# Tanh behind the first sigmoid, later side products, a direct first pair, and image writes from another queue, in an attention block with sines

## Chip, cores and metric

One core of a Trainium2 chip runs the whole kernel. The metric is the device time of one launch in microseconds; the runs of the kernel before have a median of 3207.58 us (3207.07 to 3211.48).

## The reference

The input x has 16 rows (batch entries) of 512 tokens with 128 features. There are 16 heads of 8 features.

```
x = x + 0.5 * tanh(LN(x) @ W1 @ W2 @ W3 + bias)
q, k, v = LN(x) @ Wq.T + bq, ... @ Wk.T + bk, ... @ Wv.T + bv      # 16 heads of 8
sim = q k^T / sqrt(8) / (|temperature| + 0.1)                      # 512 x 512 per head
scores = sum over 5 frequencies f of alpha[h,f] * sin(2 pi sim / f + phi[h,f])
w = sigmoid(scores); w = w / (sum(w) + 1e-10)
y = (w v) @ Wo.T + bo
x = x + (LN(y) * gamma + beta)
x = x + 0.5 * tanh(LN(x) @ W1 @ W2 @ W3 + bias)
```

Five sines of 512 x 512 values for each of 16 heads in 16 rows are the bulk of the work.

## The kernel before

**Units.** A row is done in two halves of 8 heads. A half has 40 *tiles* (8 heads x 5 frequencies), each 128 partitions x 2048 values, and they are numbered m = 0 to 39. Two heads form a *pair*, ten tiles in the order f0 f0 f1 f1 ... f4 f4. A tile is four matmuls of 128 x 512, and three matmuls fill three banks of PSUM: a *set*. A half has 54 sets (the last two of two matmuls), and tile m begins at block 4m, that is in set 4m / 3. Two groups of banks alternate, so TensorE is at most two sets ahead of ScalarE.

**Chain of a half.** TensorE multiplies the angle operands `kt` and `qt` of a pair into PSUM (line 657). ScalarE takes the sine of each set into `sins`, a ring of six tiles (line 927). VectorE adds the sines of a head, scaled, into `acc` with one instruction per tile of f > 0 (line 1262): 32 additions a half. A tile's place in the ring comes free with its addition; a tile of f = 0 goes free with that of f = 1. When all 54 sets are done, ScalarE takes the tanh of one feed-forward (line 946 for the first, row b + 2, in the first half; line 940 for the second, row b - 1, in the second half) and then eight sigmoids (line 934). TensorE multiplies the results with the values (`attend`, line 665), and VectorE copies them out (line 1144). The angles of the first two sets of the next half are computed before that, so sines start again right behind the last sigmoid.

**Side work.** Rows are pipelined: during row b, the first feed-forward and the projections of row b + 2, and the output projection and the second feed-forward of row b - 1, are laid between the sets and tiles. On TensorE constants such as `X_FF_FROM` name the set from which a product is spread, one matmul a set: x transposed, its feed-forward, values, the heads' product; in the second half x1 transposed, x2 transposed, values, x2's feed-forward, keys, queries. On VectorE `first_half(m)` and `second_half(m)` name the tile ahead of which a copy or a normalisation is done. `wa` is the copy of transposed x, `hTa` that of x1 (line 1176), `hc` that of x2 (line 1192), `xk` and `xq` are keys and queries with their bias. Each is in one order with the sets or additions of its engine, so a late copy stops TensorE's angles too. Rows 1 to 13 carry all of this ("further"); rows 14 and 15 have no row b + 2 to prepare, so `wa`, `hTa`, keys and queries and the first tanh are missing there.

**Images.** Keys and queries are split into high and low parts by VectorE (`q_hi`, `q_lo`, `k_sp`; 14 steps counted by `b_step`), written to an image in DRAM (`q_image`, `k_image`; 9 transfers for each half of the heads, counted by `b_img`) and read back pair by pair, spread to the partitions that the angle product needs (`load_pair`, 6 transfers). There are two places for pairs: pair p + 2 is loaded when TensorE has read pair p. VectorE may split the next row only when both halves of the image have been written. All transfers, the image writes too, are issued by SyncE in one order: `next_pair(i, 1)`, the image of heads 0 to 7 of row i + 1, `next_pair(i, 2)` ..., `next_pair(i, 5)`, the image of heads 8 to 15, `next_pair(i, 6)`.

**POOL** computes the reciprocal roots of the layer norms (lines 851, 867, 869, 876) and adds beta to x1 (line 873).

**The start.** The first two rows' feed-forwards are done ahead of the loop. Their x1 lies in places of `acc` that row 0 needs, so VectorE waits at tile 10 of row 0 until both have been stored (`f_stx`). All of row 0's image goes through DRAM too.

```
dve.wait_ge(b_sin, sine_ready(b, half, m) + SET_CREDIT)     # addition m waits for its sine
act.wait_ge(b_fma, ... + max(slot_freed(m) for m in begun) + SINE_CREDIT)   # a sine waits for its place in the ring
```

Of the kernel before, what the change touches and what calls it, by code (L numbers as in the profile page):

```python
# [6 lines left out]
H, HD = 16, 8  # L7
# [42 lines left out]
def build(nc, x, Wq, bq, Wk, bk, Wv, bv, Wo, bo, alpha, phi, temperature, gamma, beta,  # L50
# [4 lines left out]
    with ctx:  # L55
# [169 lines left out]
        b_img = [sem(f"b_image_written_{part}") for part in range(HALVES)]  # L225
        b_cst = sem("b_image_constants_written")
        b_ld = [sem(f"b_pair_loaded_{slot}") for slot in range(2)]
        b_t = sem("b_angles_ready")
# [66 lines left out]
        PAIR_DMAS = 6  # L295
        LAST = B - 1
# [46 lines left out]
        def _(sp):  # L343
# [22 lines left out]
            def write_queries(n, part):  # L366
# [6 lines left out]
                for at, src in ((0, hi), (1, lo), (2, hi)):  # L373
                    sp.dma_start(q_d[heads, HD * at:HD * (at + 1)].rearrange("h r f l -> h r (f l)"), src).then_inc(b_img[part], 16)

            def write_keys(part, c):
# [3 lines left out]
                for at, n_k in ((0, 2 * c), (1, 2 * c), (2, 2 * c + 1)):  # L380
                    sp.dma_start(k_d[heads, c, HD * at:HD * (at + 1), :],  # L381
                                 k_sp[rows_p, n_k, :].bitcast(F32)).then_inc(b_img[part], 16)
# [22 lines left out]

            write_image(0, 0)
# [92 lines left out]
            def row(i, first, further, more, last):  # L499
# [24 lines left out]
                if first:  # L524
                    write_image(1, 0)
                next_pair(i, 4)
                next_pair(i, 5)
                if not last:

                    sp.wait_ge(b_ld[1], (i + 1) * PAIRS_HALF * PAIR_DMAS * 16)  # L530
                    alone(sp, "sync")
                    write_image(i + 1, 1)
# [24 lines left out]
        def _(pe):  # L557
# [76 lines left out]
            first_transposes(1, 4, 2)  # L634
# [6 lines left out]
            for t in range(TC):  # L641
                values(V_FIRST, 0, t)


            def angle_set(b, half, s):
# [3 lines left out]
                for i in range(SET_SIZES[s]):  # L649
# [5 lines left out]
                    if at % PAIR_BLOCKS == 0:  # L655
                        pe.wait_ge(b_ld[slot], (b * PAIRS_HALF + pair // 2 + 1) * PAIR_DMAS * 16)
# [15 lines left out]
            X_T_FROM, X_FF_FROM, V1_FROM, OUT_FROM = (set_of(m * BLOCKS) for m in (5, 13, 18, 29))  # L672
# [689 lines left out]
```

## Time and profile before

| | |
|---|---|
| median of 3 runs | 3207.58 us |
| profiled execution | 3212.0 us, span 3210.2 us |
| ScalarE (ACT) busy | 2945.4 us, 92% |
| VectorE (DVE) busy | 2754.2 us, 86% |
| TensorE (PE) busy | 2164.8 us, 67% |
| GpSimd (POOL) busy | 86.5 us, 3% |
| mean share of the 16 DMA engines | 40.8% |
| chain that ended last | ScalarE 57%, issue 21%, TensorE 12%, VectorE 7% |

The profiled execution's time is its span and 1.8 us around it. In the timelines a row merges neighbours of one kind: start, duration from the first one's start to the last one's end, and in brackets how long the engine was idle ahead of the group and what ended that.

### The profile page before, as it was taken

How to read it: one execution, taken by the hardware profiler on the slowest of the kernel's cores; microseconds unless marked ns; L12 is line 12 of the kernel's file. 1: busy time of each engine (PE TensorE's matmuls, PEld its weight loads, DVE VectorE, ACT ScalarE, POOL GpSimd, SP SyncE). 2: the span in 40 equal slices, each digit the busy share in tenths (PEclk: the TensorE clock that was granted, in tenths of full speed). 3: DMA queues.
4: the chain of work that ended last, by engine and by line, in shares of the span. 5: the costliest groups of instructions: out<-in, count | busy, mean ns of one | idle time of the engine just before them, and what ended most of it. 6: DMA issues, size and time to landing. Idle time of an engine off the chain costs nothing.

```text
span 3210.2 us, 30889 instructions
## 1 busy us (share of the span) xinstructions
PE 2164.8 (67%) x8193; PEld 1124.4 (35%) x8193; DVE 2754.2 (86%) x2413; ACT 2945.4 (92%) x2119; POOL 86.5 (3%) x77
## 2 busy tenths in 40 slices
PE   3677666776676766666766667666767666767664
PEld 2333333433333433333433334332334333333331
DVE  3988898988889888889888998889898888898785
ACT  1999999999999999999999999999999999999995
POOL 1000000000000000000000000000000000000000
PEclk7998898988999989899988989989889889999897
DMA  4443344434444433445334444344443334453320
GB/s 118 119 128 87 99 110 119 112 87 97 109 105 116 106 84 94 110 111 127 91 89 101 105 123 104 90 97 112 108 116 98 86 101 101 117 128 95 91 65 19
DMA packets 92951, 327.23 MB, mean 102 GB/s; under 512 B 23787, under 2 KB 24818, under 8 KB 70258
## 3 DMA queue, kind: packets, MB, share of 16 engines
q1 hardware_dynamic: 92914, 326.78, 40.8%
q8 instruction: 17, 0.28, 0.0%
q14 instruction: 20, 0.16, 0.0%
HBM read 219.23 MB, written 103.55 MB: 101 GB/s over the span
## 4 chain that ended last, share of the span: by engine, by line
ACT 57%; issue 21%; PE 12%; DVE 7%; SPq 1%; DMA 1%; ACTq 1%; DVEq 0%; POOL 0%; POOLq 0%
ACT sins L927 42%; ACT acc L934 12%; PE ps L657 6%; DVE acc L1262 5%; PE ps L665 4%; ACT L934 1%; PE ps L595 1%; PE ps L590 1%; SPq L381 1%; ACTq L925 1%; ACT L940 1%; ACT L946 1%; PE ps L586 0%; DMA kt<-k_image 0%; PE ps L601 0%
## 5 line engine op out<-in xcount | busy, mean ns | idle before, releaser
L927 ACT ACTIVATE sins<-ps 128x1536 f32<-128x1536 f32 (+1 forms) x1728 | 2314.1, 1503 | 156.8 <-PE ps L657 154.4
L657 PE MATMUL ps<-qt,kt 128*128 128x512 f32 x5120 | 1715.5, 447 | 617.4 <-ACT sins L927 502.1
L1262 DVE SCALAR_TENSOR_TENSOR acc<-acc,ratio,sins 128x2048 f32<-128x2048 f32 x768 | 1754.3, 2343 | 17.0 <-ACT sins L927 16.7
L657 PEld LDWEIGHTS ps<-qt,kt 128*128 128x128 f32 x5120 | 881.5, 198 | 1313.1 <-ACT sins L927 1089.8
L1262 DVE SCALAR_TENSOR_TENSOR acc<-sins,ratio 128x2048 f32<-128x2048 f32 x256 | 592.0, 2344 | 78.8 <-ACT sins L927 78.8
L665 PE MATMUL ps<-acc,v_s 128*32 128x512 f32 x2048 | 319.5, 744 | 267.7 <-ACT acc L934 267.3
L934 ACT ACTIVATE acc<-acc,alpha_s 128x2048 f32<-128x2048 f32 x256 | 488.1, 1989 | 0.4
L1144 DVE COPY o_sb<-ps 128x512 f32<-128x512 f32 x64 | 44.2, 691 | 248.3 <-ACT sins L927 172.8
L665 PEld LDWEIGHTS ps<-acc,v_s 128*32 128x32 f32 x2048 | 55.5, 120 | 521.4 <-ACT acc L934 403.1
L927 ACT ACT_TABLE_LOAD x32 | 41.1, 1283 | 43.3 <-PE ps L657 42.7
L869 POOL TENSOR_TENSOR rs<-var,mhalf 128x8 f32<-128x8 f32 x17 | 27.8, 1636 | 1701.0 <-DVE var L993 1701.0
L586 PE MATMUL ps<-cst,hc 128*128 128x128 f32 x64 | 24.9, 399 | 67.5 <-DVE hTa L1176 57.8
L590 PE MATMUL ps<-bias_r,ones_r 2*128 2x512 f32 x48 | 26.7, 556 | 55.3 <-DVE wa L1170 37.9
L1091 DVE SCALAR_TENSOR_TENSOR q_lo<-xq,s_f,q_hi 128x512 fp32r<-128x512 f32 x80 | 58.0, 741 | 0.0
L601 PE MATMUL ps<-hTa,wqk 128*128 128x256 f32 x120 | 40.7, 422 | 17.1 <-DVE xk L1073 17.0
L607 PEld LDWEIGHTS ps<-wvT,hT 128*128 128x128 f32 x256 | 47.9, 189 | 11.0
L867 POOL TENSOR_TENSOR rs_x<-var_x,mhalf 128x4 f32<-128x4 f32 x14 | 14.1, 1008 | 1325.9 <-DVE var_x L993 1325.9
L987 DVE TENSOR_SCALAR wa<-xa,mv_x,rs_x 128x128 f32<-128x128 f32 x56 | 15.5, 340 | 35.0 <-ACT sins L927 35.0
L607 PE MATMUL ps<-wvT,hT 128*128 128x64 f32 x256 | 41.9, 247 | 0.0
L934 ACT ACT_TABLE_LOAD x32 | 41.1, 1283 | 0.6
L940 ACT ACTIVATE hc<-ps 128x512 f32<-128x512 f32 x16 | 9.6, 597 | 33.8 <-PE ps L595 33.6
L586 PEld LDWEIGHTS ps<-cst,hc 128*128 128x128 f32 x64 | 12.7, 201 | 77.1 <-issue 63.1
(124 smaller groups left out, 719.7 us busy)
## 6 DMA issues: line engine op xcount, KB each, us to landing
qt<-q_image SPq DMA_DIRECT2D x512, 320.0 KB, 5.9
q_image<-q_hi SPq DMA_DIRECT2D x64, 640.0 KB
kt<-k_image SPq DMA_DIRECT2D x256, 128.0 KB, 6.8
k_image<-k_sp SPq DMA_DIRECT2D x192, 128.0 KB
q_image<-q_lo SPq DMA_DIRECT2D x32, 640.0 KB
oT_scratch<-o_sb SPq DMA_DIRECT2D x256, 16.0 KB
hc<-oT_scratch SPq DMA_DIRECT2D x16, 256.0 KB, 2.7
xc<-x_scratch SPq DMA_DIRECT2D x16, 256.0 KB, 2.7
```

Of the source, the lines that this page charges most:

```text
L586: return nc.tensor.transpose(ps[:, bank, P * t:P * (t + 1)], src[:, t, :], ident)
L590: nc.tensor.matmul(ps[:, bank, :], ones_r[:, :], bias_r[:, n:n + 1, :].to_broadcast([2, TC, P]), start=True, stop=False)
L601: mm = nc.tensor.matmul(ps[:, bank, cols], wqk[:, n, :], src[:, cols], start=True, stop=True)
L607: mm = nc.tensor.matmul(ps[:, bank, VH * t:VH * (t + 1)], hT[:, P * t:P * (t + 1)], wvT[:, VH * half:VH * (half + 1)], start=True, stop=True)
L657: mm = nc.tensor.matmul(ps[:, (s % SETS) * BANKS_SET + i, :], kt[:, slot, a, P * kb:P * (kb + 1)], qt[:, slot, f, :], start=True, stop=True)
L665: mm = nc.tensor.matmul(ps[R * g:R * (g + 1), bank, :], v_s[:, t, q * G + g, :], acc[:, (q % QPH) * G + g, L * t:L * (t + 1)], start=(t == ...
L927: act.activation(ring[:, at:at + hi - lo, :], ps[:, bank:bank + hi - lo, :], ACT.Sin, scale=-TWO_PI_DOWN).then_inc(b_sin, 1)
L934: act.activation(acc[:, u, :], acc[:, u, :], ACT.Sigmoid, scale=alpha_s[:, h, NF - 1:NF]).then_inc(b_sig, 1)
L940: act.activation(hc[:, :, :], by_token(BK_B), ACT.Tanh).then_inc(c_th, 1)
L1091: nc.vector.scalar_tensor_tensor(out=q_lo[:, f, :], in0=xq[:, :], scalar=s_f[:, f:f + 1], in1=q_hi[:, f, :].bitcast(F32), op0=ALU.mult, op ...
L1144: nc.vector.tensor_copy(o_sb[:, slot, :], ps[:, (BK_B, BK_A)[slot], :]).then_inc(b_o, 1)
L1262: ins = nc.vector.scalar_tensor_tensor(out=acc[:, unit, :], in0=before, scalar=ratio[:, h, f - 1:f], in1=sins[:, m % SINS, :], op0=ALU.mul ...
```

## The change

Five things are changed.

1. **Tanh.** Both tanh of a row stand behind the first of the eight sigmoids instead of ahead of them.
2. **Later products.** TensorE's side products start at later sets, and VectorE's copies stand at other tiles: copy and normalisation of the start at tile 1 instead of 2, `wa` at 7 instead of 10, `hTa` at 5 instead of 8, values at 20 instead of 18, keys at 27 instead of 25.
3. **Image writes** of rows 1 and on are issued by POOL, each at the place where its condition (a pair landed, the split done) lets it, in POOL's order with its reciprocal roots.
4. **First pairs.** Pairs 0 and 1 of row 0 are copied directly from SBUF (`q_hi`, `q_lo`, `k_sp`, constants) to `qt` and `kt`, 32 transfers a pair: queries and constants from SP's queue, keys from ACT's. The image of row 0 is written behind them, both halves, still from SP's queue, and behind it the stores of the first two x1.
5. **Order of the start.** The constant `q_const` is filled by ScalarE instead of VectorE; the transposes of row 1 stand behind the projection of row 0; the last normalisation of row 1 behind the split of row 0.

```diff
@@ sync
             def load_pair(n, pair):
                 slot = pair % 2
-                if pair % PAIRS_HALF == 0:
-                    sp.wait_ge(b_img[pair // PAIRS_HALF], (n + 1) * IMAGE_DMAS * 16)
+                if pair % PAIRS_HALF == 0 and isinstance(n, int) and n == 0:
+                    sp.wait_ge(b_img0[pair // PAIRS_HALF], IMAGE_DMAS * 16)
+                elif pair % PAIRS_HALF == 0:
+                    sp.wait_ge(b_img[pair // PAIRS_HALF], n * IMAGE_DMAS * 16)
                     alone(sp, "sync")
...
+            def first_pair_queries(pair):
+                for a in range(2):
+                    h = 2 * pair + a
+                    hi, lo = (t[HD * h:HD * (h + 1), :, :].bitcast(F32).rearrange("r f l -> r (f l)") for t in (q_hi, q_lo))
+                    for c in range(2):
+                        for at, src in ((0, hi), (1, lo), (2, hi)):
+                            to = P // 2 * a + R * c + HD * at
+                            sp.dma_start(qt[to:to + HD, pair, :, :].bitcast(F32).rearrange("r f l -> r (f l)"), src).then_inc(b_first[pair], 16)
+
+            sp.wait_ge(s_ones, 5)
+            first_pair_constants(0)
+            first_pair_constants(1)
+            sp.wait_ge(b_step, SPLIT_STEPS)
+            first_pair_queries(0)
+            first_pair_queries(1)
+            for slot in range(2):
+                sp.sem_inc(b_ld[slot], PAIR_DMAS * 16)
             write_image(0, 0)
+            write_image(0, 1)
             sp.wait_ge(b_cst, IMAGE_CONSTS * 16)
-            sp.wait_ge(s_ones, 5)
-            load_pair(0, 0)
-            load_pair(0, 1)
-            write_image(0, 1)
+            sp.wait_ge(b_img0[0], IMAGE_DMAS * 16)
             for r in range(FIRST):
                 sp.wait_ge(f_xb[r], 1)
                 sp.dma_start(x1_d[r], px[r]).then_inc(f_stx[r], 16)
...
                 next_pair(i, 1)
-                if not last and not first:
-                    sp.wait_ge(b_ld[1], (i * PAIRS_HALF + HALVES) * PAIR_DMAS * 16)
-                    alone(sp, "sync")
-                    write_image(i + 1, 0)
                 next_pair(i, 2)
...
-            X_T_FROM, X_FF_FROM, V1_FROM, OUT_FROM = (set_of(m * BLOCKS) for m in (5, 13, 18, 29))
-            X1_T_FROM, X2_T_FROM, V0_FROM = (set_of(m * BLOCKS) for m in (4, 9, 13))
-            X2_FF_FROM, KEYS_FROM, QUERIES_FROM = (set_of(m * BLOCKS) for m in (17, 22, 28))
+            X_T_FROM, X_FF_FROM, V1_FROM, OUT_FROM = (set_of(m * BLOCKS) for m in (6, 15, 18, 33))
+            X1_T_FROM, X2_T_FROM, V0_FROM = (set_of(m * BLOCKS) for m in (4, 12, 16))
+            X2_FF_FROM, KEYS_FROM, QUERIES_FROM = (set_of(m * BLOCKS) for m in (20, 27, 35))
@@ gpsimd
+            def write_image(n, part):
+                pool.wait_ge(b_step, (n + 1) * SPLIT_STEPS)
+                alone(pool, "pool")
...
+                for at, src in ((0, hi), (1, lo), (2, hi)):
+                    pool.dma_start(q_d[heads, HD * at:HD * (at + 1)].rearrange("h r f l -> h r (f l)"), src).then_inc(b_img[part], 16)
+                for c in range(2):
+                    for at, n_k in ((0, 2 * c), (1, 2 * c), (2, 2 * c + 1)):
+                        pool.dma_start(k_d[heads, c, HD * at:HD * (at + 1), :],
+                                       k_sp[rows_p, n_k, :].bitcast(F32)).then_inc(b_img[part], 16)
+            def row(b, further, projected, first=False, last=False):
+                row_work(b, further, projected, first, last)
+                if not last:
+                    pool.wait_ge(b_ld[1], (b + 1) * PAIRS_HALF * PAIR_DMAS * 16)
+                    alone(pool, "pool")
+                    write_image(b + 1, 1)
+            def row_work(b, further, projected, first, last):
...
+                if not last and not first:
+                    pool.wait_ge(b_ld[1], (b * PAIRS_HALF + HALVES) * PAIR_DMAS * 16)
+                    alone(pool, "pool")
+                    write_image(b + 1, 0)
                 pool.wait_ge(n_var, b + 1)
@@ scalar
             def row(b, first, further):
                 sines(b, 0)
+                sigmoids(b, 0, range(0, 1))
                 if further:
                     act.wait_ge(a_ff, b + 1)
                     act.activation(wa[:, :, :], by_token(BK_B), ACT.Tanh).then_inc(a_th, 1)
-                sigmoids(b, 0)
+                sigmoids(b, 0, range(1, UNITS))
                 sines(b, 1)
+                sigmoids(b, 1, range(0, 1))
                 if not first:
                     x2_tanh(b)
-                sigmoids(b, 1)
+                sigmoids(b, 1, range(1, UNITS))
@@ vector
-                    if m == 2:
+                    if m == 1:
                         if not first:
                             copy_pv(b - 1, NQ - 1)
...
+                    if m == 7 and further:
+                        copy_x_transposed(b)
                     if m == 10:
...
-                        if further:
-                            copy_x_transposed(b)
...
-                    if m == 8 and further:
+                    if m == 5 and further:
                         copy_x1_transposed(b)
                     if m == 14 and not first:
                         copy_x2_transposed(b)
-                    if m == 18 and not last:
+                    if m == 20 and not last:
                         copy_values(b + 1, 0, BK_A)
-                    if m == 25 and further:
+                    if m == 27 and further:
                         take_keys(b + FIRST, BK_A)
```

ScalarE at the end of the first half of a row of the loop. Before (`sins` are sines, `wa` the tanh, `acc` the sigmoids):

```order
L927 ACTIVATE sins<-ps 128x1024
L925 REGISTER_ALU
L927 ACTIVATE sins<-ps 128x1024
L945 REGISTER_ALU
L946 ACT_TABLE_LOAD
L946 ACTIVATE wa<-ps 128x512
L934 ACT_TABLE_LOAD
L934 ACTIVATE acc<-acc,alpha_s 128x2048 x6
```

The same place in the changed kernel:

```order
L995 ACTIVATE sins<-ps 128x1024
L993 REGISTER_ALU
L995 ACTIVATE sins<-ps 128x1024
L1002 ACT_TABLE_LOAD
L1002 ACTIVATE acc<-acc,alpha_s 128x2048
L1014 REGISTER_ALU
L1015 ACTIVATE wa<-ps 128x512
L1002 ACTIVATE acc<-acc,alpha_s 128x2048 x5
```

The tanh has moved behind one sigmoid, and one of the two table loads is not in the order any more.

POOL's row of the loop before (`rs_x`, `rs` are reciprocal roots):

```order
L867 TENSOR_TENSOR rs_x<-var_x,mhalf 128x4
L869 TENSOR_TENSOR rs<-var,mhalf 128x8
L873 TENSOR_TENSOR xa<-xa,gb_bc 128x512
L876 TENSOR_TENSOR rs_x<-var_x,mhalf 128x4
```

And in the changed kernel, its row as far as the second root:

```order
L912 TENSOR_TENSOR rs_x<-var_x,mhalf 128x4
L914 ISA
L891 ISA
L895 DMA q_image<-q_hi 8x8x2560
L895 DMA q_image<-q_lo 8x8x2560
L895 DMA q_image<-q_hi 8x8x2560
L898 DMA k_image<-k_sp 8x8x512 x6
L918 TENSOR_TENSOR rs<-var,mhalf 128x8
```

Nine transfers now stand ahead of the root `rs` of the layer norms, and nine more of the same kind stand at the end of POOL's row.

VectorE at tiles 6 to 11 of the first half of a row of the loop, before:

```order
L1262 SCALAR_TENSOR_TENSOR acc<-acc,ratio,sins 128x2048
L1252 REGISTER_ALU
L1260 REGISTER_ALU
L1262 SCALAR_TENSOR_TENSOR acc<-acc,ratio,sins 128x2048
L1148 REGISTER_ALU
L1149 TENSOR_SCALAR den_row<-den_row 128x64
L1151 RECIPROCAL den_row<-den_row 128x64
L1170 COPY wa<-ps 128x512
```

And changed:

```order
L1334 SCALAR_TENSOR_TENSOR acc<-acc,ratio,sins 128x2048
L1242 COPY wa<-ps 128x512
L1324 REGISTER_ALU
L1332 REGISTER_ALU
L1334 SCALAR_TENSOR_TENSOR acc<-acc,ratio,sins 128x2048
```

The copy `wa` stands three additions earlier.

## Rows read from the trace of the kernel before

**Rows 1.** The page: busy time, share of the span and instructions of each engine.
```profile
PE 2164.8 (67%) x8193; PEld 1124.4 (35%) x8193; DVE 2754.2 (86%) x2413; ACT 2945.4 (92%) x2119; POOL 86.5 (3%) x77
```

**Rows 2.** Groups of ScalarE's instructions by shape: busy us, mean ns, idle before.
```profile
L940 ACT ACT_TABLE_LOAD x15 | 19.2, 1283 | 0.3
L946 ACT ACT_TABLE_LOAD x14 | 18.0, 1283 | 0.3
L940 ACT ACTIVATE hc<-ps 128x512 f32<-128x512 f32 x16 | 9.6, 597 | 33.8 <-PE ps L595 33.6
```

**Rows 3.** Who waited for whom: us in total, times, longest.
```profile
ACT sins L927 <- PE ps L657: 154.4, 121, 4.6
PE ps L586 <- DVE hTa L1176: 57.8, 13, 4.5
PE ps L590 <- DVE wa L1170: 37.9, 13, 2.9
```

**Rows 4.** ScalarE's timeline of one steady row (row 3).
```profile
655.60 1.28 ACT L927 ACT_TABLE_LOAD   x1
...
660.21 21.60 ACT L927 ACTIVATE sins<-ps 128x1536 f32<-128x1536 f32 x16 [0.52 <-PE ps L657]
685.89 1.45 ACT L927 ACTIVATE sins<-ps 128x1536 f32<-128x1536 f32 x1 [4.08 <-PE ps L657]
...
752.76 1.28 ACT L927 ACT_TABLE_LOAD   x1
...
776.82 13.69 ACT L927 ACTIVATE sins<-ps 128x1536 f32<-128x1536 f32 x10 [4.57 <-PE ps L657]
...
851.14 1.28 ACT L927 ACT_TABLE_LOAD   x1
```

**Rows 5.** ScalarE's timeline of row 14.
```profile
2804.74 1.28 ACT L927 ACT_TABLE_LOAD   x1
...
2873.14 6.20 ACT L927 ACTIVATE sins<-ps 128x1536 f32<-128x1536 f32 x5 [0.39 <-DVE acc L1262]
...
2895.91 1.28 ACT L927 ACT_TABLE_LOAD   x1
...
2929.40 40.91 ACT L927 ACTIVATE sins<-ps 128x1536 f32<-128x1536 f32 x31 [0.41 <-PE ps L657]
...
2988.80 1.28 ACT L927 ACT_TABLE_LOAD   x1
```

**Rows 6.** VectorE's timeline in the first half of row 3.
```profile
668.11 13.66 DVE L1262 SCALAR_TENSOR_TENSOR acc<-acc,ratio,sins 128x2048 f32<-128x2048 f32 x6
...
682.38 0.63 DVE L1170 COPY wa<-ps 128x512 f32<-128x512 f32 x1
```

**Rows 7.** SyncE's issues in the second half of row 3: start, time of issue.
```profile
807.82 11.97 SPq L381 DMA_DIRECT2D k_image<-k_sp  x6
```

**Rows 8.** POOL's timeline of row 3.
```profile
744.27 1.64 POOL L869 TENSOR_TENSOR rs<-var,mhalf 128x8 f32<-128x8 f32 x1 [86.10 <-DVE var L993]
```

**Rows 9.** Timelines of the start and of row 0, several engines.
```profile
21.89 2.81 DVE L1055 COPY sins<-phi_s 128x2560 f32<-128x2560 f32 x1
...
26.93 0.60 ACT L900 ACTIVATE hT<-ps 128x512 f32<-128x512 f32 x1 [4.90 <-PE ps L586]
...
31.24 3.44 PE L601 MATMUL ps<-hT,wqk 128*128 128x256 f32 x8
...
42.46 0.63 SPq L374 DMA_DIRECT2D q_image<-q_hi  x1
...
63.76 1.73 SPq L399 DMA_DIRECT2D qt<-q_image  x4
...
74.78 1.28 ACT L927 ACT_TABLE_LOAD   x1 [42.70 <-PE ps L657]
...
105.14 4.61 DVE L1262 SCALAR_TENSOR_TENSOR acc<-sins,ratio 128x2048 f32<-128x2048 f32 x2 [1.82 <-ACT sins L927]
```

More of the change, by code:

```diff
@@ L225, in build @@
         b_img = [sem(f"b_image_written_{part}") for part in range(HALVES)]
+        b_img0 = [sem(f"b_first_image_written_{part}") for part in range(HALVES)]
         b_cst = sem("b_image_constants_written")
         b_ld = [sem(f"b_pair_loaded_{slot}") for slot in range(2)]
+        b_first = [sem(f"b_first_row_pair_loaded_{slot}") for slot in range(2)]
         b_t = sem("b_angles_ready")
@@ L295, in build @@
         PAIR_DMAS = 6
+        FIRST_DMAS = 32
         LAST = B - 1
@@ L381, in write_keys @@
                     sp.dma_start(k_d[heads, c, HD * at:HD * (at + 1), :],
-                                 k_sp[rows_p, n_k, :].bitcast(F32)).then_inc(b_img[part], 16)
+                                 k_sp[rows_p, n_k, :].bitcast(F32)).then_inc(b_img0[part], 16)
             def write_image(n, part):
@@ L655, in angle_set @@
                     if at % PAIR_BLOCKS == 0:
+                        if isinstance(b, int) and b == 0 and pair < 2:
+                            pe.wait_ge(b_first[pair], FIRST_DMAS * 16)
                         pe.wait_ge(b_ld[slot], (b * PAIRS_HALF + pair // 2 + 1) * PAIR_DMAS * 16)
@@ L876, in row @@
                     nc.gpsimd.tensor_tensor(rs_x2[:, :], var_x2[:, :], mhalf[:, 0:TC], ALU.pow).then_inc(c_xrs, 1)
-            row(0, True, False)
+                if first:
+                    write_image(1, 0)
+            row(0, True, False, first=True)
             with pool.Fori(1, LAST - FIRST + 1) as b:
@@ L881, in _ @@
             row(LAST - 1, False, True)
-            row(LAST, False, True)
-            row(B, False, True)
+            row(LAST, False, True, last=True)
+            row_work(B, False, True, False, True)
         @block.scalar
@@ L900, in first_copy, with first_pair_keys @@
                 act.activation(dst, by_token(bank), ACT.Copy).then_inc(f_c[r], 1)
+            def first_pair_keys(pair):
+                act.wait_ge(s_ones, 5)
+                for a in range(2):
+                    h = 2 * pair + a
+                    for c in range(2):
+                        for at, n in ((0, 2 * c), (1, 2 * c), (2, 2 * c + 1)):
+                            to = P // 2 * a + R * c + HD * at
+                            act.dma_start(kt[to:to + HD, pair, a, :].bitcast(F32),
+                                          k_sp[HD * h:HD * (h + 1), n, :].bitcast(F32)).then_inc(b_first[pair], 16)
             def first_tanh(r, bank):
@@ L928, in sines, with sigmoids @@
                                    ACT.Sin, scale=-TWO_PI_DOWN).then_inc(b_sin, 1)
-            def sigmoids(b, half):
-                for u in range(UNITS):
+            def sigmoids(b, half, units):
+                for u in units:
                     h = half * UNITS + u
@@ L1095, in split @@
                     for part in range(HALVES):
-                        dve.wait_ge(b_img[part], n * IMAGE_DMAS * 16)
+                        if isinstance(n, int) and n == 1:
+                            dve.wait_ge(b_img0[part], IMAGE_DMAS * 16)
+                        else:
+                            dve.wait_ge(b_img[part], (n - 1) * IMAGE_DMAS * 16)
                 dve.wait_ge(b_xk, n + 1)
```

42 lines of the change are left out of this document (26 added, 16 removed).

## Prediction

> **What bounds the kernel now.** I read the page first: ScalarE is busy for 2945.4 us, 92% of the span, VectorE for 2754.2, and TensorE, the next, for 2164.8 [rows 1]. So I ask only two things of the trace: what fills ScalarE, and what opens its gaps. The waits answer the second: ScalarE's sines waited 121 times for angles from TensorE, 154.4 us in all, and TensorE in turn waited 13 times for VectorE's copy of `hTa` (57.8 us) and 13 times for its copy of `wa` (37.9 us) [rows 3]. ScalarE's own timeline shows where. One steady row runs from the table load at 655.60 to the one at 851.14, 195.54 us, its halves meeting at 752.76. It has one gap of 4.08 us in the first half and one of 4.57 us in the second [rows 4]. I write S for the start of a half's sines (656.89 and 754.05, 1.29 behind the load). Row 14 is the control: it has no row b + 2 to prepare, so neither copy is in it, and it runs from 2804.74 to 2988.80, 184.06 us [rows 5]. Of the 11.5 us between the two, 1.9 are a second tanh with its table load, and the rest is gap.
>
> Why the gap: TensorE does set s of the angles when ScalarE frees the banks of set s - 2, at about S + 0.6 + 1.35(s - 1), with 1.35 us a set (21.60 / 16) [rows 4]. The first product of the first half stands in set 17, so it is reached near S + 22 to 23. The copy it needs is made behind VectorE's tile 9, at 682.38, that is until S + 26.1 [rows 4, 6]. TensorE is only two sets ahead, so its wait goes straight through to ScalarE.
>
> **The change, part by part.** *Tanh behind the first sigmoid, products later (rows 1 to 13).* The 29 loads of the tanh table (15 and 14) take 1.28 us each, and the 16 tanh of line 940 have 15 loads: the one that has none follows sigmoids directly [rows 2]. So tanh runs on the sigmoid's table, and the order of the new kernel has no load there. The loads lie on ScalarE's own path and their going is a full gain. I don't subtract gaps; I build the new row from row 14, where they are absent.
> - First half: row 14's took 91.17 us (2804.74 to 2895.91) without a tanh. Add the tanh, 0.60 [rows 2]. In it ScalarE waited 0.39 us at 2873.14 for an addition [rows 5]: the ring of six tiles was full, so from here VectorE's pace counts. A row of the middle has one more copy there (`wa`, 0.63 us, 0.55 net of overlap [rows 6]), and it is added in full: 91.17 + 0.60 + 0.55 = 92.3.
> - Second half: row 14's took 92.89, with a tanh load (1.28) and a wait of 0.41 for angles at 2929.40 that belongs to the product now moved [rows 5]. VectorE does four small pieces there (`hTa`, `hc`, values, keys) against three in row 14's first half, so I give it the same ring wait and one piece more, 0.39 + 0.6: 92.89 - 1.28 - 0.41 + 1.0 = 92.2.
> - The new row is 184.5 us, 11.0 less than 195.54. Thirteen rows give **143 us**.
>
> Does each moved product now find its operand? VectorE adds 6 tiles in 13.66 us, 2.28 each [rows 6], from S + 6. `wa` behind tile 6 (5 adds) is there at S + 18.5, its product at set 20 is reached at S + 26. `hTa` behind tile 4 (3 adds) is there at S + 14, set 16 at S + 21. `hc` behind tile 13 (10 adds) is there at S + 30, set 26 at S + 34. The keys behind tile 26 (21 adds) at S + 56, set 46 at S + 61. The least margin is 4 us. The tanh comes some 2.0 us (a sigmoid) less 1.3 later; VectorE needs it only when its last adds are done, several us behind the last sine.
>
> *Rows 14 and 15.* One tanh load each and the 0.41: 1.7 each, **3.4 us**.
>
> *The start.* TensorE's projection stood at 31.24 behind the transposes of row 1, though `hT` was copied by 27.53 [rows 9]. Now it follows the copy, and the copy comes sooner since the 2.81 us fill of `q_const` [rows 9] leaves VectorE (by half of it, since POOL's root lay beside it: between 0 and 2.8). The split is then done near 37.3, not 42.46. An image half is 3 x 640 + 6 x 128 KB = 2.69 MB and took 21.3 us from first issue (42.46) until the loads behind it could start (63.76): 126 GB/s [rows 9]. Pair 0 now comes directly from SBUF: 12 x 80 + 24 x 16 KB = 1.34 MB before it, 10.7 us at that rate, so angles near 49 and the first sine near 51 against 76 (the table load before it stood at 74.78 [rows 9]). That is 25 us, but I don't count it. SP issues both image halves (5.38 MB) and only behind them the stores of the first two x1 and the load of pair 2, and VectorE waits for these stores at tile 10 of row 0. 2.3 + 5.38 MB at 126 to 138 GB/s from 37.3 on end at 93 to 98, the stores at 95 to 100. VectorE adds tile 12 right behind, near 99, where before it was at 105.14 [rows 9]. So most of the 25 us is given back while ScalarE's ring is full: 6 us stay, and 1.3 for the tanh load of row 0; its second half loses 1.5 of small waits. **9 us**; bounds 3 (stores at 102) and 25 (no wait at tile 10).
>
> *Image writes from POOL's queue.* On SP they block the queue: the six key writes of a half alone took 11.97 us of issue at 807.82 [rows 7]. What waits behind them are the loads of pairs 4 and of the next row's pair 0, which are used only after ScalarE's eight sigmoids; so ScalarE gains nothing, and I put 0. On POOL they take a place too. They start when the same pair has landed, about 50 us into a half (807.82 less 3.9 for the query writes, less 754.05). Behind them on POOL stands the reciprocal root of the layer norms (744.27, S + 87 [rows 8]), and VectorE waits for that. The room is 36 us for 9 issues, 4.0 us each. No row shows a transfer issued by POOL: the nearest are SP's, 0.63 us with a free queue [rows 9] and 2.0 (11.97 / 6) with a full one [rows 7], so 6 to 18 us in all, and 0 on the path at either end. The second condition is that the image has landed when VectorE overwrites the split, behind 32 adds (73 us) and small work, near S + 83. It lands at S + 50 + 21, plus up to 6 for a pair load (1.5 MB) mixed in: S + 77. The cover is 6 us, and beyond it every us costs 1 us a row. Nothing below 0 is to be had but ring waits.
>
> Sum: 143 + 3.4 + 9 = 155. The profiled execution took 3212.0 (span 3210.2 and 1.8 around it), so 3057; the median of the runs is 4.4 lower, so **3052**.
>
> A rule against this change: the Trainium skill (SBUF — State Buffer, "SBUF: two separate sides") says a transfer issued by GpSimd has its descriptors written by that engine through a port pair it shares with VectorE, and that a VectorE instruction in a two-port mode locks it out. By that rule, if the long adds held the pair, the writes would crawl and the time would be that of the second rival below; if they don't, the sum above stands. No row here has POOL at work beside a long add.
>
> **The rivals.** *VectorE becomes the bound, by more than I counted (15 in 100).* For it: it is busy 2754.2 us [rows 1], 172 a row against a new row of 184, and the 0.39 [rows 5] shows it at the limit already. Against: per half it needs 32 adds (73) and about 15 us of the rest, 88 of 92. If the adds run slower beside POOL's writes, or the image lands some us late, each half of 28 loses 1 to 2.5 us more: 3080 to 3120.
>
> *POOL can't issue beside the adds, and the kernel gets slower (12 in 100).* If every POOL issue has to wait for VectorE to pause, the nine writes start when the adds end (S + 82), take 6 to 18 us, and the root that VectorE needs stands behind them: 5 to 15 us lost. In the second half the image then lands 21 us or more behind its start, which the next split waits for: 20 to 35 us. That is 25 to 50 us a row, against 11 won: 3207 + 15 x (14 to 39), 3420 to 3800. It decides from 11 us a row on, i.e. from a POOL issue of some 5.2 us or an image that lands beyond S + 94. Against it: POOL's root and addition at 744.27 ran at their usual time between VectorE's instructions [rows 8], which says little.
>
> *The start keeps its 25 us (6 in 100).* If the x1 stores don't wait behind the images: 3052 - 16 = 3036.
>
> *The forecast as worked out (67 in 100)*: 3052, own range 3038 to 3075.
>
> **Numbers.** A difference of 0.2% (6 us) is what a measurement of this kernel can tell. Of the cases only the second rival is slower, so faster 0.87, same 0.01, slower 0.12. The range 3030 to 3110 takes in the forecast, the start's bound and most of the first rival: 83 in 100.
>
> **What would show it.** Right: no table load at the tanh; steady rows of 184 to 185 us between loads; no wait of TensorE for `wa`, `hTa` or `xk`; new short waits of ScalarE's sines for VectorE's adds near set 49 of each half; first sine near 51 us, then a gap of ScalarE before 100 us while VectorE waits for the x1 stores. Wrong: POOL's reciprocal root later than S + 87, VectorE waiting for an image write ahead of the split, adds longer than 2.35 us while POOL issues, or ring waits over 2 us a half.

## Result and the profile after

| | before | after |
|---|---|---|
| median of 4 runs | 3207.41 us | **3073.59 us** (3072.39 to 3074.34) |
| profiled execution, span | 3212.0, 3210.2 us | 3074.34, 3072.5 us |
| row 1 begins (table load of its sines) | 264.43 | 273.30 |
| rows 1 to 13, mean of one | 195.41 us | 184.35 us |
| rows 14; 15 to the end | 184.06; 221.4 us | 182.66; 219.95 us |

The ratio of the times is 0.958, 95% interval 0.9563 to 0.9596. The forecast of 3052 was 21.6 us too low. The table says where most of it lies: the rows gave what was worked out for them (13 x 11.06 = 144 us), and row 1 began 8.9 us later instead of some 9 us sooner. Some 4 us more come from the last step of the sum: it took 4.4 us off because the profiled execution before lay above its median, and after it lies only 0.75 above.

The page of the kernel after (first its engines, then one of its groups: busy time, mean ns of one, then the idle time ahead of them and what ended it):

```profile
PE 2121.9 (69%) x8193; PEld 1079.3 (35%) x8193; DVE 2751.3 (90%) x2412; ACT 2906.7 (95%) x2091; POOL 239.3 (8%) x347
...
L898 POOL DMA_DIRECT2D k_image<-k_sp x180 | 100.7, 567 | 3.9 <-issue 3.9
```

ScalarE is 38.7 us less busy [rows 1]; the 29 tanh loads that are gone [rows 2] are 37.2 of it. The waits (total, times, longest) answer to [rows 3]:

```profile
ACT sins L995 <- DVE acc L1334: 29.5, 83, 3.6
ACT sins L995 <- PE ps L680: 25.0, 43, 3.7
...
PE ps L680 <- DMA kt<-k_image: 12.1, 15, 1.3
```

The 154.4 us for TensorE's angles are 25.0, and TensorE's waits for `hTa` and `wa` are no longer in the list. In their place stand 83 short waits for VectorE's additions: the ring of sines is full. ScalarE's timeline of row 2 answers to [rows 4], in the form described ahead of those rows:

```profile
458.07 1.28 ACT L995 ACT_TABLE_LOAD   x1
...
462.68 27.00 ACT L995 ACTIVATE sins<-ps 128x1536 f32<-128x1536 f32 x20 [0.52 <-PE ps L680]
489.96 32.42 ACT L995 ACTIVATE sins<-ps 128x1536 f32<-128x1536 f32 x24 [0.28 <-DVE acc L1334]
522.57 4.14 ACT L995 ACTIVATE sins<-ps 128x1536 f32<-128x1536 f32 x3 [0.19 <-DVE acc L1334]
527.10 5.05 ACT L995 ACTIVATE sins<-ps 128x1536 f32<-128x1536 f32 x4 [0.39 <-DVE acc L1334]
...
533.59 1.28 ACT L1002 ACT_TABLE_LOAD   x1
534.88 2.00 ACT L1002 ACTIVATE acc<-acc,alpha_s 128x2048 f32<-128x2048 f32 x1
536.79 0.58 ACT L1015 ACTIVATE wa<-ps 128x512 f32<-128x512 f32 x1
537.27 13.34 ACT L1002 ACTIVATE acc<-acc,alpha_s 128x2048 f32<-128x2048 f32 x7
550.63 1.28 ACT L995 ACT_TABLE_LOAD   x1
...
555.23 43.12 ACT L995 ACTIVATE sins<-ps 128x1536 f32<-128x1536 f32 x32 [0.52 <-PE ps L680]
...
642.76 1.28 ACT L995 ACT_TABLE_LOAD   x1
```

From 458.07 to 642.76 are 184.69 us, the first half 92.56 of them. Both 4 us gaps are gone (in the second half 32 sets now run in one stretch from 555.23); gaps of 0.2 to 0.5 us are left, three of those in the first half behind VectorE, close to what the new row's sum had for them. The tanh at 536.79 has no table load of its own.

The start is another picture. First SP's queue, then the engines' own timelines between 58 and 122 us; they answer to [rows 9]:

```profile
43.06 0.62 SPq L419 DMA_DIRECT2D kt<-sins  x1
43.73 1.05 SPq L429 DMA_DIRECT2D qt<-q_hi  x1
...
77.19 1.58 SPq L429 DMA_DIRECT2D qt<-q_hi  x1
79.03 1.35 SPq L377 DMA_DIRECT2D q_image<-q_hi  x1
...
99.76 10.40 SPq L384 DMA_DIRECT2D k_image<-k_sp  x6
110.29 2.90 SPq L445 DMA_DIRECT2D x_scratch<-acc  x2
113.57 2.08 SPq L404 DMA_DIRECT2D qt<-q_image  x4
```

```profile
71.12 0.60 ACT L951 ACTIVATE hTa<-ps 128x512 f32<-128x512 f32 x1 [44.72 <-issue]
80.67 1.28 ACT L995 ACT_TABLE_LOAD   x1 [8.95 <-PE ps L680]
81.96 2.79 ACT L995 ACTIVATE sins<-ps 128x1536 f32<-128x1536 f32 x2
...
119.30 1.45 ACT L995 ACTIVATE sins<-ps 128x1536 f32<-128x1536 f32 x1 [3.57 <-DVE acc L1334]
```

```profile
78.96 2.90 PE L680 MATMUL ps<-qt,kt 128*128 128x512 f32 x6 [38.85 <-SPq L438]
```

```profile
116.26 0.75 DVE L1146 TENSOR_SCALAR xq<-ps,bqk 128x512 f32<-128x512 f32 x1 [6.58 <-DMA x_scratch<-acc]
116.93 4.61 DVE L1334 SCALAR_TENSOR_TENSOR acc<-sins,ratio 128x2048 f32<-128x2048 f32 x2
```

SP's 16 copies of the constants (the last is the first line above) are issued from 28.41 to 43.68, so the queries, split at 37.92, have to wait for SP for 5.8 us. The 24 query copies occupy SP's queue from 43.73 to 78.77. Only then does SP release TensorE (line 438), and the first sine starts at 81.96; it was forecast near 51 and stood at 76.08 before. The images follow from 79.03, the x1 stores at 110.29, and VectorE adds tile 12 at 116.93, against 105.14 before and 99 forecast.

### The profile page after: what moved, and what is told of

It is laid out like the page before. It is cut to its first block, busy times and chain, and to the rows that moved or that the text cites. A ratio compares the mean times of both kernels' runs of the same rounds, so it can differ in the third digit from the quotient of the medians.

```text
span 3072.5 us, 30937 instructions
## 1 busy us (share of the span) xinstructions
PE 2121.9 (69%) x8193; PEld 1079.3 (35%) x8193; DVE 2751.3 (90%) x2412; ACT 2906.7 (95%) x2091; POOL 239.3 (8%) x347
## 4 chain that ended last, share of the span: by engine, by line
ACT 51%; issue 23%; DVE 15%; PE 6%; SPq 3%; ACTq 1%; DMA 0%; DVEq 0%; POOL 0%; POOLq 0%
ACT sins L995 37%; DVE acc L1334 14%; ACT acc L1002 12%; PE ps L688 4%; PE ps L680 2%; ACT L1002 1%; SPq L429 1%; SPq L384 1%; ACTq L993 1%; SPq L377 0%; ACT hc L1008 0%; SPq L417 0%; PE ps L616 0%; ACT wa L1015 0%; SPq L419 0%
## 5 line engine op out<-in xcount | busy, mean ns | idle before, releaser
L680 PE MATMUL ps<-qt,kt 128*128 128x512 f32 x5120 | 1655.2, 433 | 609.0 <-ACT sins L995 557.7
L1334 DVE SCALAR_TENSOR_TENSOR acc<-acc,ratio,sins 128x2048 f32<-128x2048 f32 x768 | 1753.3, 2348 | 0.0
L680 PEld LDWEIGHTS ps<-qt,kt 128*128 128x128 f32 x5120 | 841.4, 190 | 1324.2 <-ACT sins L995 1172.5
L1334 DVE SCALAR_TENSOR_TENSOR acc<-sins,ratio 128x2048 f32<-128x2048 f32 x256 | 591.6, 2343 | 62.5 <-ACT sins L995 62.5
L895 POOL DMA_DIRECT2D q_image<-q_hi x60 | 35.1, 584 | 1378.7 <-DMA kt<-k_image 1325.8
L898 POOL DMA_DIRECT2D k_image<-k_sp x180 | 100.7, 567 | 3.9 <-issue 3.9
L1155 DVE TENSOR_SCALAR q_hi<-xq,s_f 128x512 fp32r<-128x512 f32 x80 | 40.0, 501 | 0.0
```

What stands on the lines that cost most here:

```text
L680: mm = nc.tensor.matmul(ps[:, (s % SETS) * BANKS_SET + i, :], kt[:, slot, a, P * kb:P * (kb + 1)], qt[:, slot, f, :], start=True, stop=True)
L895: pool.dma_start(q_d[heads, HD * at:HD * (at + 1)].rearrange("h r f l -> h r (f l)"), src).then_inc(b_img[part], 16)
L898: pool.dma_start(k_d[heads, c, HD * at:HD * (at + 1), :], k_sp[rows_p, n_k, :].bitcast(F32)).then_inc(b_img[part], 16)
L1155: nc.vector.tensor_scalar(q_hi[:, f, :], xq[:, :], s_f[:, f:f + 1], None, ALU.mult).then_inc(b_step, 1)
L1334: ins = nc.vector.scalar_tensor_tensor(out=acc[:, unit, :], in0=before, scalar=ratio[:, h, f - 1:f], in1=sins[:, m % SINS, :], op0=ALU.mul ...
```

## Experiments

Each run is compared with the kernel before on the same chip, which stood at 3208.66 to 3209.76 us there and at 3207.41 beside the kernel after; the differences named are to the 3073.59 us of the kernel after, so one of 2 us or less says nothing. "Row 1" is the time of the table load ahead of its sines.

**1. Tanh ahead of the sigmoids again**, all else as after.

```diff
                 sines(b, 0)
-                sigmoids(b, 0, range(0, 1))
...
-                sigmoids(b, 0, range(1, UNITS))
+                sigmoids(b, 0, range(UNITS))
...
```

> The changed kernel with both tanh back ahead of the first sigmoid. Theory (the 29 table loads of 1.28 us lie on ScalarE's own path and were a full gain): 37 us more than the changed kernel, 3074 + 37 = 3111 us, and steady rows of 184.7 + 2.6 = 187.3 us. Rival (VectorE sets the pace of the changed kernel, so ScalarE's loads would be covered by VectorE's lag): under 20 us more, rows under 186.

Measured: 3116.10 us (3115.45 to 3117.07), ratio 0.9711 (0.9695 to 0.9728), 42.5 us slower than after. The tanh table is loaded again 29 times. The timeline of row 2 in this kernel:

```profile
536.59 1.28 ACT L1014 ACT_TABLE_LOAD   x1
...
538.50 1.28 ACT L1002 ACT_TABLE_LOAD   x1
539.80 15.25 ACT L1002 ACTIVATE acc<-acc,alpha_s 128x2048 f32<-128x2048 f32 x8
555.07 1.28 ACT L995 ACT_TABLE_LOAD   x1
```

From the end of the sines to the next sine load it is 555.07 - 536.59 = 18.48 us, against 550.63 - 533.59 = 17.04 in the kernel after. So a tanh between sigmoids saves 1.44 us, its 1.28 us load and 0.16 of overlap: neighbours on one table overlap by 0.1 us (534.88 + 2.00 is 0.09 beyond 536.79), neighbours across a load don't. A row has two, 2.88 of the 2.93 us that its mean row grew.

**2. Side products and copies at their old sets and tiles**, all else as after.

```diff
-            X_T_FROM, X_FF_FROM, V1_FROM, OUT_FROM = (set_of(m * BLOCKS) for m in (6, 15, 18, 33))
-            X1_T_FROM, X2_T_FROM, V0_FROM = (set_of(m * BLOCKS) for m in (4, 12, 16))
-            X2_FF_FROM, KEYS_FROM, QUERIES_FROM = (set_of(m * BLOCKS) for m in (20, 27, 35))
+            X_T_FROM, X_FF_FROM, V1_FROM, OUT_FROM = (set_of(m * BLOCKS) for m in (5, 13, 18, 29))
+            X1_T_FROM, X2_T_FROM, V0_FROM = (set_of(m * BLOCKS) for m in (4, 9, 13))
+            X2_FF_FROM, KEYS_FROM, QUERIES_FROM = (set_of(m * BLOCKS) for m in (17, 22, 28))
...
```

> The changed kernel with TensorE's side products and VectorE's copies at the sets and tiles of the kernel before; all else as changed. Theory (the gaps of 4.1 and 4.6 us a row came from products ahead of their copies): steady rows of 195.5 - 2.6 = 193.0 us, 8.3 more than now in each of 13 rows, so 3074 + 108 = 3182 us, with TensorE waiting for the copies wa and hTa 13 times each again. Rival (part of the row's gain came from the image writes leaving SP's queue, so that pairs land sooner): clearly less than 108, rows of 190 or below.

Measured: 3177.41 us (3176.72 to 3179.85), ratio 0.9903 (0.9886 to 0.9919), 103.8 us slower than after. Its waits:

```profile
ACT sins L995 <- PE ps L680: 146.3, 115, 4.6
...
PE ps L607 <- DVE hTa L1248: 57.8, 13, 4.5
...
PE ps L611 <- DVE wa L1242: 44.8, 14, 6.9
```

These are the lines of [rows 3] again, and the 4.57 us gap is back too. The moved products carry most of the gain: 104 us, and the tanh 42.5. That the two add to 146.3 us, near the 144 + 2.85 that rows 1 to 15 gained, is in part chance, for both hold something of row 0: row 1 begins 4.4 us later here and 1.1 in run 1. Of a row of the loop (mean of rows 1 to 13) the products give back 7.62 us (191.97) where 8.3 were expected, the tanh 2.93. That is 10.55 of the 11.06 that both together won; the other 0.5 us a row, 6.6 us in all, comes back in neither run alone, and no run here says why.

**3. Image writes from SP again**, all else as after.

```diff
                 next_pair(i, 1)
+                if not last and not first:
+                    sp.wait_ge(b_ld[1], (i * PAIRS_HALF + HALVES) * PAIR_DMAS * 16)
+                    alone(sp, "sync")
+                    write_image(i + 1, 0)
...
```

> The changed kernel with the image writes of rows 1 and on issued from SP again, at their old places. Theory (what they block on SP is needed only behind eight sigmoids): no difference, 3074 within 5 us, rows of 184.7; TensorE waits for a pair ahead of a half's first set, and ScalarE doesn't. Rival (SP's issue of 16 us now holds pairs that the faster row needs): 1 us or more a row, 3090 or above.

Measured: 3072.91 us (3071.95 to 3074.51), ratio 0.9577 (0.9561 to 0.9593): 0.7 us from after, less than the runs scatter. The nine writes of a half take SP 16 us of issue here (from 506.34 to 522.27, the six key writes 11.98 of them), and TensorE feels it, with 57.1 us of waits for a pair against 12.1 after; ScalarE doesn't:

```profile
PE ps L690 <- DMA kt<-k_image: 57.1, 15, 4.2
...
ACT sins L994 <- DVE acc L1333: 33.2, 83, 7.4
```

```profile
535.50 2.93 PE L690 MATMUL ps<-qt,kt 128*128 128x512 f32 x6 [3.89 <-DMA kt<-k_image]
```

TensorE waits for the next half's first pair (3.89 us up to 535.50 in row 2) while ScalarE is in its sigmoids, from 532.69 to 549.74, so the wait ends long before the next sines need the angles. In the kernel after the writes are issued by POOL while VectorE adds. First POOL's timeline, then VectorE's, at the same place:

```profile
507.42 0.61 POOL L895 DMA_DIRECT2D q_image<-q_hi  x1 [46.76 <-DMA kt<-k_image]
...
509.13 3.35 POOL L898 DMA_DIRECT2D k_image<-k_sp  x6
```

```profile
508.20 2.35 DVE L1334 SCALAR_TENSOR_TENSOR acc<-acc,ratio,sins 128x2048 f32<-128x2048 f32 x1
```

Nine issues take 5.1 us, one behind the other, beside an addition that keeps its 2.35 us. The Trainium skill (SBUF — State Buffer, "SBUF: two separate sides") says a two-port VectorE instruction would hold POOL's descriptor writing back; in this trace neither side is held back, 0.57 us an issue and 2348 ns for an addition on the mean (2343 before), and in the 10 us from 505 on the DMA engines moved 1.09 MB against 1.02 with SP as the issuer (run 3's own trace), so these additions are no such case. The Trainium skill also says (DMA: Bandwidth & Descriptors, "Issuing engines are not separate DMA queues") that another issuing engine saves only the time of issue; the trace agrees: the move took 16 us of issue off SP each half and changed the time by nothing, as nothing that ScalarE needs waited behind it.

**4. The whole old start** (pairs and image through DRAM, old order of the engines ahead of the loop), rows as after. **5. The old way of the pairs with the new order**: the direct copies are gone, the rest of the start is as after. The edit of run 5:

```diff
+            write_image(0, 0)
+            sp.wait_ge(b_cst, IMAGE_CONSTS * 16)
             sp.wait_ge(s_ones, 5)
-            first_pair_constants(0)
-            first_pair_constants(1)
-            sp.wait_ge(b_step, SPLIT_STEPS)
-            first_pair_queries(0)
-            first_pair_queries(1)
-            for slot in range(2):
-                sp.sem_inc(b_ld[slot], PAIR_DMAS * 16)
-            write_image(0, 0)
+            load_pair(0, 0)
+            load_pair(0, 1)
             write_image(0, 1)
-            sp.wait_ge(b_cst, IMAGE_CONSTS * 16)
-            sp.wait_ge(b_img0[0], IMAGE_DMAS * 16)
...
-            act.wait_ge(b_step, SPLIT_STEPS)
-            first_pair_keys(0)
-            first_pair_keys(1)
...
```

> The changed kernel with the whole start of the kernel before (row 0's image through DRAM, old order on TensorE, VectorE and ScalarE); tanh, products and POOL's writes as changed. Theory (the new start lost time: row 1 began at 273.3 against 264.4 before, though 2.8 us of tanh load and waits had gone from row 0): row 1 begins near 262, 3074 - 11 = 3063 us. Rival (the later row 0 is due to the new places of the products, not to the start): 3074 within 4 us, row 1 near 273.

> The changed kernel with only the direct first pairs undone: row 0's image goes through DRAM in the old order of transfers, while the new order of the start on TensorE, VectorE and ScalarE stays. Theory (the direct copies cost, the new order gains 5 us): first sine near 71, row 1 begins near 257, 3074 - 16 = 3058 us, the fastest so far. Rival (the order gives nothing because transfers decide): as the whole old start, near 3063.

Measured: start_old 3061.99 us (3059.86 to 3062.58), ratio 0.9541 (0.9525 to 0.9557), row 1 at 262.79. start_dram **3055.96 us** (3053.24 to 3059.05), ratio 0.9528 (0.9512 to 0.9544), row 1 at 254.84. Three steps lead from the 264.43 before to the 273.30 after, and the traces of these two runs give each its size: 1.6 us won in row 0 itself (262.79), 8.0 won by the new order (254.84), and **18.5 lost by the direct copies** (273.30). The medians say 6.0 for the order and 17.6 for the copies. In run 5 the image goes through DRAM, the loads of the pairs are issued from 59.19 and the first sine stands at 71.38:

```profile
37.98 0.63 SPq L377 DMA_DIRECT2D q_image<-q_hi  x1
...
59.19 1.73 SPq L404 DMA_DIRECT2D qt<-q_image  x4
```

**6. The x1 stores ahead of the images**, the direct copies kept.

```diff
+            for r in range(FIRST):
+                sp.wait_ge(f_xb[r], 1)
+                sp.dma_start(x1_d[r], px[r]).then_inc(f_stx[r], 16)
             write_image(0, 0)
             write_image(0, 1)
...
-            for r in range(FIRST):
-                sp.wait_ge(f_xb[r], 1)
-                sp.dma_start(x1_d[r], px[r]).then_inc(f_stx[r], 16)
```

> The changed kernel with the two x1 stores issued ahead of row 0's image writes instead of behind them. Theory A (VectorE's wait of 6.6 us at tile 10 for these stores is on the path): up to 6 us less, 3068. Theory B (pair 2's load, also behind the images, is next and stops ScalarE at nearly the same time): 3074 within 3 us.

Measured: 3070.27 us (3069.63 to 3071.71), ratio 0.9569 (0.9553 to 0.9585), row 1 at 271.45, 1.9 us sooner. VectorE's wait is gone, but pair 2, loaded behind both images, now comes too late:

```profile
124.76 0.80 PE L680 MATMUL ps<-qt,kt 128*128 128x512 f32 x1 [3.66 <-DMA kt<-k_image]
```

**7. Transfers by their partitions.** As run 5, but ahead of row 0's image stand three copies of 64 partitions within SBUF (640 KB each, one at a time), and the query part of the image of heads 0 to 7 is written head by head, 24 transfers of 8 partitions (80 KB each) to DRAM. It asks whether the direct copies are slow because both their ends lie in SBUF, or because they touch 8 partitions.

```diff
...
+                    for n_probe in range(3):
+                        sp.dma_start(spare, (hi, lo, hi)[n_probe]).then_inc(b_probe, 16)
+                        sp.wait_ge(b_probe, (n_probe + 1) * 16)
+                    for h in range(H // 2):
+                        for at, t in ((0, q_hi), (1, q_lo), (2, q_hi)):
+                            sp.dma_start(q_d[h, HD * at:HD * (at + 1)].rearrange("r f l -> r (f l)"),
+                                         t[HD * h:HD * (h + 1), :, :].bitcast(F32).rearrange("p f l -> p (f l)")).then_inc(b_img0[part], 16)
...
```

> A measurement of transfers at the start, image through DRAM. Three copies from SBUF to SBUF of 64 partitions (640 KB each, to a spare place), one after the other, then the 24 query writes of heads 0 to 7 as transfers of 8 partitions each to DRAM (80 KB) instead of 3 of 64 partitions. Theory P (transfers that touch only 8 partitions of SBUF run at half rate, whatever the other side is): the wide SBUF copies run at 100 GB/s or more (under 7 us each), the narrow writes to DRAM at about 64 GB/s (1.92 MB in some 30 us). Theory S (SBUF to SBUF is slow in itself): wide copies at about 64 GB/s (10 us each), narrow writes to DRAM in some 15 us. Its time is not a kernel's: it has extra copies.

Measured once: 3087.24 us. Its SP queue, and then two stretches of it (busy time and instructions of each engine, then TensorE's granted clock, the DMA share and GB/s):

```profile
37.96 0.51 SPq L380 DMA_DIRECT2D acc<-q_hi  x1
42.99 0.48 SPq L380 DMA_DIRECT2D acc<-q_lo  x1
...
52.92 0.30 SPq L384 DMA_DIRECT2D q_image<-q_hi  x1
...
80.31 6.06 SPq L395 DMA_DIRECT2D k_image<-k_sp  x6
```

```profile
60.00:70.00 10.00, 0.00 (x0) 0.00 (x0) 0.00 (x0) 0.00 (x0) 0.00 (x0) 1.00 0.48 72
84.00:88.00 4.00, 0.00 (x0) 0.00 (x0) 0.00 (x0) 0.00 (x0) 0.00 (x0) 1.00 0.48 167
```

Each wide copy within SBUF takes 5.0 us with its latency, 128 GB/s. The 1.92 MB of narrow writes to DRAM are issued in 27.4 us, from 52.92 to 80.31, in which the queue moved 64 GB/s on the mean and 72 in the stretch shown. So the other end doesn't matter. Nor does the smaller size of a transfer explain it: from 84 to 88 us only the six key writes are under way, 128 KB each over 64 partitions, not much larger than the 80 KB of a narrow write, and they move 167 GB/s. What is left as the difference is the eight partitions; widths between 8 and 64 were not run. The same stretch of the kernel after, the direct copies:

```profile
60.00:70.00 10.00, 0.00 (x0) 0.00 (x0) 0.00 (x0) 0.00 (x0) 0.00 (x0) 1.00 0.48 64
```

**8. Both halves of the image in one**, each transfer over 128 partitions, otherwise as run 5.

```diff
-                write_queries(n, part)
+                hi, lo = (t[:, :, :].bitcast(F32).rearrange("p f l -> p (f l)") for t in (q_hi, q_lo))
+                for at, src in ((0, hi), (1, lo), (2, hi)):
+                    sp.dma_start(q_d[:, HD * at:HD * (at + 1)].rearrange("h r f l -> h r (f l)"), src).then_inc(b_img0[0], 16)
...
```

> As start_dram, but row 0's image is written in 9 transfers of 128 partitions (all heads) instead of twice 9 of 64. Theory (a transfer whose outer dimension on the DRAM side is 8 heads is done by half of the DMA engines: the share stood at 0.40 to 0.50 while one ran): twice the bytes in the same 21 us, so the first sine stays within 2 us of start_dram's, the share rises above 0.8 in that stretch, and the time is that of start_dram or up to 3 us less. Rival (a byte limit): the first sine comes 10 us or more later and the time is 5 us or more above start_dram's.

Measured: 3058.45 us (3058.10 to 3059.50), ratio 0.9533 (0.9517 to 0.9549). The stretch 44 to 50 us, in this kernel and then in run 5:

```profile
44.00:50.00 6.00, 0.00 (x0) 0.00 (x0) 0.00 (x0) 0.00 (x0) 0.37 (x1) 0.50 0.98 360
```

```profile
44.00:50.00 6.00, 0.00 (x0) 0.00 (x0) 0.00 (x0) 0.00 (x0) 0.48 (x1) 0.50 0.49 174
```

Both halves, 5.38 MB, are written between 37.80 and 60.08, the time that one half takes in run 5 (37.98 to 59.19). The time isn't better for it: the first pair needs one half only and gets it at nearly the same moment (first sine 72.34 against 71.38). It is 2.5 us above run 5, where 0 to 3 us less were expected; the two intervals overlap, but row 1 begins 3.0 us later (257.87) in the traces. TensorE's granted clock from 75 to 80 us was 0.65 here and 0.89 in run 5; whether that is the reason was not tried. So three widths have three rates: 128 partitions 360 GB/s, 64 partitions 174, eight 64 to 72. The Trainium skill (SBUF — State Buffer, "Door 1: The DMA port swizzle") says that a transfer's rate follows from how many of the 16 ports its partitions reach: 128 partitions reach all, 64 reach half, and by its formula eight neighbours reach two. The trace agrees on the factor of two between the first widths; for single heads it shows 64 to 72 GB/s, where the page's 27.2 a port gives an estimate of 54 for one transfer, and transfers of two heads may have been under way at once, which no run separates.

**9 and 10. The release for each pair**, without and with the x1 stores ahead of the images. TensorE may begin pair 0 when its own queries are there.

```diff
...
             first_pair_queries(0)
+            sp.sem_inc(b_ld[0], PAIR_DMAS * 16)
             first_pair_queries(1)
-            for slot in range(2):
-                sp.sem_inc(b_ld[slot], PAIR_DMAS * 16)
+            sp.sem_inc(b_ld[1], PAIR_DMAS * 16)
...
```

> The changed kernel, but SP releases TensorE for pair 0 as soon as pair 0's twelve query copies are issued, and for pair 1 behind pair 1's; no transfer moves. In the changed kernel both releases stand behind all 24 query copies (78.77 us), and the first sine is at 81.96. Theory A (row 0 is shifted by its first sine alone): pair 0's angles can be had near 62, ScalarE is held by the issue of its key copies until 71.1 and then copies hTa, so the first sine comes near 73, 9 us sooner, and row 1 begins near 264 instead of 273.3: about 3064.6. Theory B (the row is held by what is queued behind both image halves, the x1 stores that landed near 113 and the load of pair 2): the first sine comes near 73 all the same, ScalarE fills the ring and waits about 9 us longer before 120, row 1 begins at 272 to 273.3, and the time is 3072 to 3074.

> The same release for each pair, and the stores of the first two x1 ahead of the image writes as in the run stores_first (row 1 at 271.45, 3070.3 us). Theory A: both gains add, row 1 near 262, about 3061.5. Theory B: with the x1 stores gone from behind the images, the load of pair 2 is still there; it is needed behind 26 sets, near 73 + 37 = 110 us, and landed near 125 in stores_first, so TensorE and with it ScalarE wait some 13 us there, row 1 begins at 270 to 271.5, and the time is 3068.5 to 3070.5.

Measured: release_each 3074.40 us (3071.28 to 3075.33), ratio 0.9577 (0.9561 to 0.9593), row 1 at 272.87; release_stores 3070.29 us (3069.30 to 3071.76), ratio 0.9568 (0.9552 to 0.9584), row 1 at 269.94. In the first, ScalarE starts 9.5 us sooner and gives it back:

```profile
72.47 5.48 ACT L995 ACTIVATE sins<-ps 128x1536 f32<-128x1536 f32 x4
...
119.20 1.45 ACT L995 ACTIVATE sins<-ps 128x1536 f32<-128x1536 f32 x1 [13.36 <-DVE acc L1334]
```

In the second it gives back most of it at pair 2:

```profile
124.32 1.45 ACT L995 ACTIVATE sins<-ps 128x1536 f32<-128x1536 f32 x1 [9.71 <-PE ps L680]
```

Theory B holds in both: what sets when row 0 is done is not the first sine but what stands in SP's queue behind both images.

## Why the prediction was right, and where it was wrong

- **Rows 1 to 13: right.** A new row was put at 184.5 us and measured 184.35 on the mean; 143 us forecast, 144 measured. The row without the gaps (row 14) was the right base, and the ring waits counted for VectorE's extra pieces came: 0.2 to 0.4 us each in the rows of the loop, 83 with the three of row 0, which are longer (4.8 us together). Runs 1 and 2 give the parts back one at a time, 2.93 and 7.62 us of a row's 11.06; the 0.5 between is not accounted for.
- **Rows 14 and 15: right.** 3.4 forecast, 1.40 + 1.45 = 2.85 measured.
- **Image writes: right at 0**, with the price between 0.63 and 2.0 us an issue settled at 0.57, just below it. POOL's root came at 543.65, S + 84.3, before the S + 87 of [rows 8]. The other condition held with room: VectorE began to overwrite the split at 634.35, S + 82.4 of that half, and its list of waits has none for an image write. Run 3 shows the 0 directly. The slower rival, that POOL can't issue beside additions, fell with the two timelines of run 3; and the additions, at 2348 ns, did not slow down as the first rival wanted.
- **The start: wrong in its size and sign**, 9 us won forecast, 8.9 lost. The step that failed is "10.7 us at that rate": the direct copies were priced with the 126 GB/s of the image half [rows 9], whose transfers span 64 partitions, though each of theirs touches 8. The queries and keys of two pairs (2.30 MB) and what was left of their constants took from 37.95 to 78.96; the queues moved 64 GB/s from 50 to 70 us and 66 on the mean of the 41 us, where the assumed rate needs some 21. Behind them the images ran at 172 GB/s (5.38 MB from 79.03 to 110.29), faster than assumed, so the end of the queue came at 110 instead of 93 to 98. The bounds of the step, 3 to 25 us won, had no loss in them at all. The rest of the step was sound: the split was done at 37.9 (37.3 forecast), the x1 stores did hold VectorE ahead of tile 12, and the early angles were given back in the ring, as run 9 shows.
- **Three things were not in the step at all.** SP was still issuing the constants when the split was done, so the first query copy went out at 43.73 instead of 37.9. SP's one release behind both pairs' queries, and ScalarE's 24 key issues of 1.38 us each, ahead of its copy of `hTa` at 71.12, put the first sine at 81.96, and at 72.47 where each pair has its own release (run 9). The release by itself cost nothing in the end, since run 9's time is that of after; the constants and the key issues were not tried alone. And the load of pair 2, which the step names without a price, stands behind the images as well: with the x1 stores moved ahead it takes over the wait (runs 6 and 10).
- **The size of the order's part.** Reordering the start was costed at a sooner split only. It is worth 8.0 us in the traces and 6.0 in the medians with the pairs through DRAM (runs 4 and 5). Of the 8.0, 5.4 are the first sine (76.81 to 71.38) and 2.5 a row 0 that is shorter from there on (2.0 of it ScalarE's waits for angles, 5.8 us against 3.8). TensorE's granted clock may have a part in that: from 95 to 100 us it was 0.69 in run 4 and 1.00 in run 5, and no run separates it from the order. With the direct copies these gains had nowhere to go. Which of the reordered pieces earns what was not tried.
- **The whole.** That 3073.59 us still lies in the range of 3030 to 3110, and by 1.4 us inside the forecast's own 3038 to 3075, is the width of these ranges and not the step of the start: they were drawn for a ring that waits more and for a start that wins less, and not for one that loses.

The version to keep is that of run 5: the changed kernel without the direct copies, 3055.96 us, 17.6 us less than after, with ratios to before that don't overlap (0.9512 to 0.9544 against 0.9563 to 0.9596). Its 6.0 us over run 4 are less sure, since the two intervals overlap and stand on different runs of before. The image writes on SP changed nothing in the changed kernel (run 3); beside run 5's start that was not tried.

## What to carry to other kernels

Price a transfer by the row of a transfer of the same shape, partitions above all, not by a rate in GB/s taken from a wider one: a shortcut that saves a trip through DRAM but moves eight partitions at a time can be slower than the trip. When an early phase gets faster, follow the queue to the last thing that the next phase needs from it, since the gain counts only if that comes sooner too. Where an engine waits 4 us for an operand that is made 3 us too late, a place a few steps further down for the product takes the whole wait away, and a row of the same kernel without that operand tells in advance how long the new row will be.

## What the runs showed of the hardware

- Transfers of 8 partitions ran at 64 to 72 GB/s at a DMA share of 0.48, whether the other end was SBUF or DRAM; of 64 partitions at 174 GB/s with a share of 0.49 (640 KB each) and 167 with 0.48 (128 KB each); of 128 at 360 GB/s with 0.98.
- An issue from POOL took 0.57 us with VectorE's additions running, and one from SP 0.62 us with a free queue, 1.46 us (80 KB) to 2.0 us (128 KB) once the queue was full.
- A pair load issued while POOL's image was being written took 11.52 us of issue for its four query parts (at 512.90), against 1.72 for the same at 477.34; ScalarE did not wait for it.
- A tanh between two sigmoids needs no table load and overlaps each neighbour by 0.1 us.
